# Two-layer transformer kernel: the last four turns of layer 2 written out as a part of their own

**Trace summary.** How to read it: one execution, slowest core, us unless ns; L and a number is a source line. 1 busy time by engine, 2 the same in 40 slices (tenths; PEclk the granted TensorE clock), 3 DMA queues, 4 the chain that set the end, 5 groups by cost and what they waited for, 6 DMA issues and landing times.

```text
span 1221.9 us, 25243 instructions
## 1 busy us (share of the span) xinstructions
PE 1099.6 (90%) x10158; PEld 661.0 (54%) x10158; DVE 777.7 (64%) x1605; ACT 593.5 (49%) x818; POOL 502.2 (41%) x476
## 2 busy tenths in 40 slices
PE   7999999999995565999999999999999999997673
PEld 3667677677674333545555555555554554553331
DVE  5786786786764266667667667667767767654400
ACT  3443443443530201566666566566656566554551
POOL 1443543533533653363364265256247336420000
PEclk9999999999998868999999999999999999996876
DMA  5000000000000323433543443453353454440112
GB/s 184 19 9 10 18 9 10 18 10 9 1 2 6 90 47 73 96 100 86 122 118 93 115 127 91 113 124 97 106 128 100 107 123 113 104 105 30 39 62 63
DMA packets 83307, 87.87 MB, mean 72 GB/s; under 512 B 11527, under 2 KB 65816, under 8 KB 83064
## 3 DMA queue, kind: packets, MB, share of 16 engines
q1 hardware_dynamic: 62696, 55.38, 19.8%
q10 hardware_dynamic: 20496, 30.89, 8.0%
HBM read 42.66 MB, written 34.41 MB: 63 GB/s over the span
## 4 chain that ended last, share of the span: by engine, by line
PE 47%; DVE 6%; DMA 6%; POOL 3%; ACT 3%; issue 2%; ACTq 1%; SPq 0%; POOLq 0%; DVEq 0%
PE l_AVB L1145 13%; PE l_MB L1085 8%; PE l_TB L1128 5%; PE l_G L1200 4%; PE l_X L1223 4%; PE l_MB L1103 3%; DMA head_rows<-l_avs 3%; PE l_TB L1103 3%; DVE l_negmax L1275 2%; DVE l_negmax L1277 2%; ACT l_E L1011 1%; PE l_G L1214 1%; PE l_G L1171 1%; PE l_G L1173 1%; PE l_X L1191 1%
## 5 line engine op out<-in xcount | busy, mean ns | idle before, releaser
L1011 ACT ACTIVATE l_E<-l_TB 128x1024 f32<-128x1024 f32 x310 | 317.7, 1025 | 271.8 <-PE l_TB L1103 270.1
L1275 DVE TENSOR_REDUCE l_negmax<-l_MB 128x2 f32<-128x1024 f32 x124 | 151.7, 1224 | 127.7 <-PE l_MB L1103 127.3
L1085 PE MATMUL l_MB<-l_K,l_Q 48*128 48x512 bf16 x992 | 124.1, 308 | 60.6 <-DMA l_K<-qk_parts 29.1
L1277 DVE TENSOR_REDUCE l_negmax<-l_MB 128x2 f32<-128x768 f32 x124 | 118.7, 957 | 79.3 <-PE l_MB L1103 79.3
L1145 PE MATMUL l_AVB<-l_E,l_V 128*16 128x512 f32 (+3 forms) x2048 | 163.9, 464 | 3.0 <-ACT l_E L1011 2.9
L1085 PEld LDWEIGHTS l_MB<-l_K,l_Q 48*128 48x128 bf16 x992 | 34.0, 94 | 186.8 <-issue 58.8
L936 POOL TENSOR_SCALAR l_mparts<-l_negmax 128x64 bf16<-128x64 f32 x16 | 6.2, 389 | 306.4 <-DVE l_negmax L1280 306.4
L1128 PE MATMUL l_TB<-l_Q,l_K 51*128 51x512 bf16 x992 | 122.2, 304 | 7.9 <-ACT l_E L1011 7.9
L1145 PEld LDWEIGHTS l_AVB<-l_E,l_V 128*16 128x16 f32 x2048 | 55.5, 101 | 98.2 <-issue 78.1
L1280 DVE TENSOR_REDUCE l_negmax<-l_MB 128x4 f32<-128x1024 f32 x62 | 75.8, 1223 | 31.1 <-PE l_MB L1103 31.1
L1103 PE MATMUL l_TB<-l_mask_kq,l_identb 64*128 64x64 bf16 x620 | 94.8, 230 | 0.0
(11 more groups left out here) (180 smaller groups left out, 2284.0 us busy)
## 6 DMA issues: line engine op xcount, KB each, us to landing
head_rows<-l_avs ACTq DMA_DIRECT2D x64, 256.0 KB, 2.6
l_Q<-qk_parts SPq DMA_DIRECT2D x192, 64.0 KB
qk_parts<-l_parts SPq DMA_DIRECT2D x31, 384.0 KB, 2.7
l_K<-qk_parts SPq DMA_DIRECT2D x180, 64.0 KB
l_rope<-l_rope SPq DMA_DIRECT2D x64, 128.0 KB, 2.1
resid<-x SPq DMA_DIRECT2D x16, 256.0 KB, 2.8
l_heads<-head_rows ACTq DMA_DIRECT2D x16, 256.0 KB, 3.8
l_normed<-recip_rows ACTq DMA_DIRECT2D x16, 256.0 KB, 3.3
```

Of the source, the lines that this page charges most:

```text
L1011: nc.scalar.activation(E[:, buf, 1024 * n:1024 * n + 1024], banks[:, :, :].rearrange("p b c -> p (b c)"), ACT.Exp, scale=SCALE).then_inc(e ...
L1085: pe.matmul(banks[:, h % 2, lo:lo + w], Q[rows, m.par, g, qt * P:w], K[rows, m.par, g, 0:w], start=i < 2, stop=False, skip_group_check=True)
L1275: last = red(negmax[:, m.par, 3, h:h + 2], banks[:, :, :], AX.X, ALU.max, negate=True)
L1277: red(negmax[:, m.par, 2, h:h + 2], banks[:, :, 0:384], AX.X, ALU.max, negate=True)
```

**Starting point.**

| what | value |
|---|---|
| three runs, median (lowest to highest) | 1219.76 us (1215.52 to 1221.04) |
| profiled execution, its own time | 1223.7 us |
| its span, first to last instruction | 1221.9 us |
| mean granted TensorE clock | 0.948 |
| PE busy | 1099.6 us (90%) |
| DVE, ACT, POOL busy | 777.7 (64%), 593.5 (49%), 502.2 us (41%) |

**Task.**

```python
xn = _layernorm(x)
x = x + attention(xn) + ffn(xn)
```

```python
scores = jnp.einsum('bhqd,bhkd->bhqk', q, k) * scale
scores = jnp.where(causal[None, None], -jnp.inf, scores)
attn = jax.nn.softmax(scores, axis=-1)
out = jnp.einsum('bhqk,bhkd->bhqd', attn, v)
return out.transpose(0, 2, 1, 3).reshape(B, T, C) @ Wo.T
```

**Modification.** Turns 17 to 20 are no longer run by `turn`. `over_sequences` stops after 17 turns (0 to 16), and every engine then runs a function `drain` written for the 47 steps that are left (`STEPS`). Four things differ from what those turns did:

- Scores alternate between TB and the bank pair GB (G0 and G1 joined) from unit 274 on. `scores` then waits for the exponentials of two units back.
- Maxima stand beside two steps of three (`maxima_left`), so that the 22 units are spread over 32 steps; before, each of the first 22 steps had one. MB is used for maxima only.
- The maxima of the last sequence (`LAST`, number 15) go on quad by quad: `split_quad_max` on POOL, `quad_max_rows` on PE (transposes of 12 rows into X, after steps 12, 19, 27 and 34, `ROWS_AT`), a copy to `quad_mT` on ACT and two DMAs on SP, with a semaphore per quad (`quad_m_in`), for which the first score of that quad waits.
- The output product of sequences 12 to 15 goes to bank X, and the values of a quad follow the second score of the next quad (`i % UN == 3`) and no longer its first.

The copies, loads, stores and products of the last sequences are placed anew by step numbers; the instructions themselves are the same ones, moved into functions. The core of the diff:

```diff
-    for i in range(NSEQ + stages - 1):
+    for i in range(NSEQ + stages - 1 - drained):
...
+        quad_mT = sb("quad_mT", [3 * 4, 4, S], BF16)
...
-        AVB, X, G = psum("AVB", [P, 512]), psum("X", [P, 512]), [psum("G0", [P, 512]), psum("G1", [P, 512])]
+        AVB, X, GB = psum("AVB", [P, 512]), psum("X", [P, 512]), psum("GB", [P, 2, 512])
+        G = [GB[:, 0, :], GB[:, 1, :]]
...
+        T_LEFT, M_LEFT = 4 * UN * (NSEQ - 3) + 3 * UN - SHIFT, 4 * UN * (NSEQ - 1) - SHIFT
+        STEPS, LAST = 4 * UN * NSEQ - T_LEFT, Seq(NSEQ - 1, 3)
+
         def score_banks(number):
-            return MB if number >= T_TURNS and number % 2 else TB
+            return GB if number > T_LEFT and (number - T_LEFT) % 2 else TB
...
+        def maxima_left(i):
+            p = M_LEFT + (2 * i + 2) // 3
+            return p if i % 3 != 2 and p < 4 * UN * NSEQ else None
...
+        ROWS_AT = (12, 19, 27, 34)
...
+            def quad_max_rows(sp, q):
+                sp.wait_ge(mT_ok, NSEQ + q)
+                for half in range(2):
+                    lo = 64 * half + ROWS
+                    sp.dma_start(Q[lo:lo + 3, LAST.par, 2 * q:2 * q + 2, :], quad_mT[half:12:2, q, :]).then_inc(quad_m_in[q], 16)
+
+            def drain(sp):
+                max_rows(sp, LAST.back(1))
+                quad_max_rows(sp, 0)
+                store_out(sp, LAST.back(3))
+                quad_max_rows(sp, 1)
+                quad_max_rows(sp, 2)
+                store_out(sp, LAST.back(2))
+                quad_max_rows(sp, 3)
+                store_out(sp, LAST.back(1))
+                store_out(sp, LAST)
...
+            def drain(pool):
+                split_max(LAST.back(1))
+                split_quad_max(0)
+                normalised(LAST.back(3))
+                split_quad_max(1)
+                split_quad_max(2)
+                normalised(LAST.back(2))
+                split_quad_max(3)
+                normalised(LAST.back(1))
+                normalised(LAST)
...
+            def drain(act):
+                for i in range(STEPS):
+                    exponentials(*score_left(i))
+                    if i > 5 and (i - 6) % UN == 0:
+                        store_heads(*quad_left((i - 6) // UN))
+                    if i == 5:
+                        copy_max_rows(LAST.back(1))
+                    if i - 1 in ROWS_AT:
+                        copy_quad_max_rows(ROWS_AT.index(i - 1))
+                    if i >= 5 and i % UN == 0:
+                        copy_values(*quad_left(i // UN - 1))
...
             def scores(t, q, n):
-                if n == 0:
+                if n == 0 and t.i < LAST.i:
                     pe.wait_ge(m_in, 32 * (t.i + 1))
+                elif n == 0:
+                    pe.wait_ge(quad_m_in[q], 32)
...
-                banks, free = score_banks(number), number - 1 if number > T_TURNS else number
+                banks, free = score_banks(number), number - 1 if number > T_LEFT else number
...
+            def drain(pe):
+                for i in range(STEPS):
+                    number = maxima_left(i)
+                    if number is not None:
+                        seq, unit = divmod(number, 4 * UN)
+                        maxima(Seq(seq, 3), *divmod(unit, UN))
+                    seq, q, n, buf = score_left(i)
+                    scores(seq, q, n)
+                    if i == 0:
+                        ffn_output(LAST, 0)
+                    if i == 4:
+                        max_rows(LAST.back(1))
+                    if i in ROWS_AT:
+                        quad_max_rows(ROWS_AT.index(i))
+                    if i == 14:
+                        pe.wait_ge(mT_ok, LAST.i + 1)
+                        output(LAST.back(3), X)
+                    if i == 30:
+                        pe.wait_ge(mT_ok, LAST.i + 3)
+                        output(LAST.back(2), X)
+                    if i % UN == 3:
+                        all_values(i // UN)
+                all_values(9)
...
+            def drain(dve):
+                for number in range(M_LEFT, 4 * UN * NSEQ):
+                    p = number - M_LEFT
+                    seq, unit = divmod(number, 4 * UN)
+                    rowmax(Seq(seq, 3), *divmod(unit, UN))
+                    if p == 0:
+                        add_ffn(LAST)
+                    if p == 1:
+                        reciprocals(LAST.back(3))
+                    if p == 11:
+                        add_output(LAST.back(3), X)
+                    if p == 13:
+                        reciprocals(LAST.back(2))
```

More of the change, by code:

```diff
@@ L752, in layer1 @@
         mT_ps, mT_ok, m_in = sem("mT_ps"), sem("mT_ok"), sem("m_in")
+        quad_m_in = [sem("m_in_quad%d" % q) for q in range(4)]
         m_ps, max_ok = sem("m_ps"), sem("max_ok")
@@ L866, in turn @@
                 if on[3]:
-                    sp.wait_ge(mT_ok, t.i + 1)
-                    for half in range(2):
-                        lo = 64 * half + ROWS
-                        sp.dma_start(Q[lo:lo + 3, t.par, :, :], mT[half:3 * NH:2, :]).then_inc(m_in, 16)
+                    max_rows(sp, t)
                 if on[1]:
@@ L887, in swap_pairs @@
                     sp.dma_start(rope[r:P:2, side, 1, :], rope[1 - r:P:2, side, 0, :]).then_inc(swap_in[side], 16)
-            over_sequences(sp, turn, 3, LAG + 1)
+            over_sequences(sp, turn, 3, LAG + 1, LAG - 1)
+            drain(sp)
             sp.wait_ge(stored, 16 * NSEQ)
@@ L940, in split_max, with split_quad_max, normalised @@
                 ch.end()
+            def split_quad_max(q):
+                ch, tt = quad_max_chain, nc.gpsimd.tensor_tensor
+                nm, left = negmax[:, LAST.par, :, 4 * q:4 * q + 4], maxrest[:, :, 4 * q:4 * q + 4]
+                part = lambda k: mparts[:, :, 12 * q + 4 * k:12 * q + 4 * k + 4]
+                ch.begin(pool, Seq(q, 1))
+                pool.wait_ge(max_ok, UN * (4 * LAST.i + q + 1))
+                pool.wait_ge(mT_ps, LAST.i)
+                ch.step(nc.gpsimd.tensor_scalar(part(0), nm, 1.0, None, ALU.mult))
+                tt(part(1), nm, part(0), ALU.subtract)
+                ch.step(tt(left, nm, part(0), ALU.subtract))
+                ch.last(tt(part(2), left, part(1), ALU.subtract))
+                ch.end()
+            def normalised(v):
+                pool.wait_ge(o_in, 32 * (v.i + 1))
+                pool.wait_ge(r_in, 16 * (v.i + 1))
+                nc.gpsimd.tensor_tensor(normed[:, :], heads[:, :], normed[:, :], ALU.mult).then_inc(normed_ok, 1)
+            def drain(pool):
[8 more added lines that the diff above has]
+                normalised(LAST)
             def turn(pool, s, on):
@@ L965, in turn @@
                         nc.gpsimd.tensor_tensor(x, x, prm("wo_b"), ALU.add).then_inc(biased_ok, 1)
-            over_sequences(pool, turn, 3, LAG + 1)
+            over_sequences(pool, turn, 3, LAG + 1, LAG - 1)
+            drain(pool)
         @block.scalar
@@ L998, in load_recip, with exponentials @@
                                                     ap=[[S, NH], [0, DH], [1, S]])).then_inc(r_in, 16)
+            def exponentials(seq, q, n, buf):
+                act.wait_ge(t_ps, UN * (4 * seq.i + q) + n + 1)
+                if n == 0:
+                    if past(4 * seq.i + q - 1):
+                        act.wait_ge(av_ps, 4 * seq.i + q - 1)
+                banks = score_banks(UN * (4 * seq.i + q) + n)
+                nc.scalar.activation(E[:, buf, 1024 * n:1024 * n + 1024], banks[:, :, :].rearrange("p b c -> p (b c)"),
+                                     ACT.Exp, scale=SCALE).then_inc(exp_ok, 1)
@@ L1004, in turn @@
                     if live:
[L1005 to L1012 removed]
+                        exponentials(seq, q, n, buf)
                     if k in STORED_AT:
@@ L1160, in general @@
                 if k == 3 and on[3]:
[L1161 to L1166 removed]
+                    max_rows(t)
                 if k == 1 and on[1]:
@@ L1226, in general, with all_values @@
                         mm.then_inc(ffn_ps, 1)
+            def drain(pe):
[21 more added lines that the diff above has]
+                all_values(9)
+                pe.wait_ge(mT_ok, LAST.i + 4)
+                output(LAST.back(1), X)
+                output(LAST, X)
+            def all_values(z):
+                seq, q = quad_left(z)
+                for kb in range(NT):
+                    values(seq, q, kb, (q + 1) % 2)
             def turn(pe, s, on):
@@ L1246, in turn @@
                             values(seq, q, kb, (j + 1) % 2)
-            over_sequences(pe, turn, 3, LAG + 1)
+            over_sequences(pe, turn, 3, LAG + 1, LAG - 1)
+            drain(pe)
         @block.vector
```

169 lines of the change are left out of this document (114 added, 55 removed).

**After the run.** Change in run time: -1.6%.

The changed kernel took 1203.55 us (median of four executions, 1194.05 to 1206.9), beside 1220.4 us for the kernel before, measured with it: a ratio of 0.984, 95% interval 0.980 to 0.988. The medians are 17 us apart, the ratio makes it some 20 us. Two later measurements on other chips gave 0.982 (0.979 to 0.985) and 0.987 (0.980 to 0.993). The forecast was 1200 us and 19.5 us less.

What follows compares the result with a forecast made beforehand. PE, idle half of every step in the last four turns waiting for banks, loses clock. 75.2 us at full clock plus 0.30 x 41.5 gave 87.7 instead of 107.2, so 19.5 less: 1200 us, range 1189 to 1211.

Steps and rivals of the forecast that it cites:

- Maxima to scores, two to three: Maxima part: maxima stay 1.89 us apart, 39.7 us from first to last, with 1.5 scores in each cycle instead of one.
- The row wait: Before sequence 14's first scores: PE newly waits about 2 us for the DMA of its rows of maxima, bounds 0 and 4.
- The second pair: Scores of the drain: alternating TB and GB lets the third score go, needing only exponentials two back, at 1.02 us each.
- The last quads: Three remaining quads without maxima: ScalarE sets the pace, 6.5 us each instead of 7.28, 19.4 us for three.
- The clock: Last four turns: half-clock share 0.30, bounds 0.1 and 0.5, at 41.5 us for the whole stretch at half clock.
- the sum at full clock: Last four turns to the last values matmul, all at full clock: 75.2 us against 86.4 before, 11.2 us less.
- The line from PE's busy share to the clock: Last four turns: a line between two measured stretches turns 71% PE busy into a half-clock share of 0.38; 0.30 was taken.
- The rule: Skill page on rotating through PSUM banks: the clock swings, so two pairs would not raise the full-clock share.
- Share staying at 0.50: Rival for the last four turns: half-clock share stays 0.50, 96.0 us, 11.2 us saved, 1208.6 us in all; chance 0.24.
- everything at half clock: Rival for the last four turns: PE never gets back to full clock, 116.7 us, 9.5 us slower, 1229 us; chance 0.04.
- maxima that pace every step: Rival: maxima still pace every step, or rows come late; within 6 us of before, some 1216 us; chance 0.06.
- The clock nearly throughout: Rival for the last four turns: half-clock share 0.1, 79.4 us, 27.8 us saved, 1192 us in all; chance 0.14.

Runs made afterwards that it cites:

- The kernel with early rows: Changed kernel with sequence 14's maxima transposes moved ahead into the first values block and ScalarE's copy two exponentials earlier: 1200.27 us, ratio 0.979; again 1199.67 us, 0.980.
- the kernel before, filled: Kernel before with three unread matmuls of 256 columns behind each score unit of the last four turns: 1213.18 us, ratio 0.990.
- the filled kernels: Kernel before with unread matmuls added (1213.18 us), and changed kernel on one pair while maxima are left, with unread matmuls added (1222.47 us, ratio 0.996).

**Why the prediction was right, and where it was not.**

- **Maxima to scores, two to three.** Right. Maxima are 1.80 us apart and two scores go by in one interval, one in the next. The maxima part was put at 51.5 us at full clock, 2.0 of it the row wait. The kernel with early rows ran it at clock 1.00 in 49.8 us, without that wait: the sum without it is 49.5. The changed kernel's own 56.9 us holds the wait and the half-clock stretch behind it.
- **The second pair.** The step said that it lets the third score go. With it gone and the idle time filled, about 12 us are lost in the maxima part, against 11.6 by the same sums (33 steps of 1.61 instead of 1.26 us). The sum's 11.2 us at full clock is another quantity, as it takes in the last quads; the mechanism, a score that waits for the only pair, is shown by the 1.68 us from one exponential to the next.
- **The row wait.** Put at about 2 us, bounds 0 and 4; it is 2.77. PE came to the score where the sum had it: 1115.73 (1118.50 less 2.77), 11.2 us after step 0 against 11.3. The rows came late: 3.76 us from the end of ScalarE's copy (1114.74) to the score, not the 2.75 taken from before. The 2.75 ended at the last bytes moved; in the changed kernel the DMA engines moved nothing after 1117.75, and the score began 0.75 us later. What the sum did not price is what follows: in each of the three profiles such a wait went with 6.8 us at half clock, with a values block in it.
- **The last quads.** 6.5 us forecast, 7.12 and 6.69 measured, the first with a copy of quad rows that the sum left out; ScalarE idle 1.45 forecast, 1.51 and 1.53 measured. The whole from the last maxima is 24.9 us against 2.0 + 19.4 + 2.3 = 23.7.
- **The clock: the step that failed.** A half-clock share of 0.30 at 41.5 us for the whole made 12.5 us. Both factors were off. The mean clock of 0.94 is a share of 0.12. And the price: the kernel before, filled and at a clock of 1.00, takes 91.2 us and not 86.4. The sum left out the last values block (2.35 us), and some 2 us are the added matmuls' own; with 107.1 - 91.2 = 15.9 us for half the time the whole costs 31.8 us, or some 36 without those 2 us. So the clock costs the changed kernel some 0.12 x 31.8 = 3.8 us (an estimate) instead of 12.5. Against that error of some 9 us stands the sum at full clock, short by some 3 us (81.8 - 3.8 = 78.0 against 75.2), so that the part was forecast 6 us too long: 87.7 us at about 0.85, measured 81.8 at 0.94. That the whole time still met the forecast is in part luck: in this pair of profiles the changed kernel's part began 9.0 us later, and the profile of before had the longest last part of three.
- **The line from PE's busy share to the clock** was where the 0.30 came from, and rested on two points. It gave a share of 0.38 for this part and the trace has 0.12; the clock could not be read off it.
- **The rule.** In the traces the clock rose from 0.75 to 0.94 when all scores went over to two pairs, and was 0.83 when they went back to one beside the maxima. The Trainium skill, page "TensorE: Matmul & The Clock Gate", section "A second HAM failure mode: psum-queue depth-cycling", tells of a kernel that cycles through PSUM banks, pauses often between its groups of matmuls and so swings between the two clock levels. This trace agrees that the clock can swing there, with two stretches at 0.50 in the changed part; what the prediction drew from it, that two pairs would not raise the share of full clock, did not come true, and here the measurement decides. Ahead of the first of the two stretches PE waited for a DMA, 2.77 us in all; what set off the second is open.
- **The rivals.** Share staying at 0.50 and everything at half clock did not happen, nor did maxima that pace every step. The clock nearly throughout (0.1, 1192 us) is what the share became, and its 79.4 us for the part are nearer to the measured 81.8 than the forecast's 87.7; the whole time did not follow, because of what the full-clock sum lacked and of the later start.
- **Gain against gain.** In the part the three profiles of each kernel have means of 105.4 and 81.5 us, 23.9 us less (25.4 in the first pair). From the filled kernels, 10 to 12 of these are structure (91.2 to 79, less what the added matmuls cost) and 12 to 14 clock, an estimate. The forecast had 11.2 and 8.3. Of the four differences only the pair and the spreading were undone alone; what the rows by quads and the later place of the values bring was not tested by itself.

**What to carry to other kernels.**

Where two chains alternate on one engine, count how many items of the faster chain fit into one cycle of the slower one, and give them as many buffers; then spread the slower chain so that this many are there. Here the pair without the spreading brought about half of the gain (0.992), the spreading without the pair none (1.001), both together 0.984. Before restructuring for a low clock, fill the idle time with work that nobody reads: one such run tells about how much of a loss is clock (at least 16 us of 107 here) and how much is waiting, as long as the added work does not itself hold up what others wait for. And take the start of a stretch from several profiles before reading a few microseconds into it.

**What the runs showed of the hardware that was not expected.**

- Three matmuls that nobody reads behind each score unit (0.50 us for the three in a trace at full clock) raised the granted clock of the stretch from 0.75 to 1.00 and made the kernel before 12 us faster.
- The point where the last turns of the kernel before begin lay at 1095.5, 1106.3 and 1114.0 us in three profiles of the same program, and at 1102.8 in the filled one, which is the same up to there.
- From ScalarE's copy to the score that needed its rows 3.76 us passed in the changed kernel, and in the last 0.75 us of them no DMA moved anything.
- A wait of PE of 2.77 to 2.81 us for the rows went with 6.8 us at half clock in three of three profiles, and with the rows sent earlier neither was there in two of two.
